# A convolution-and-MLP ranking tower on one core: the first level of the sum over rows, by adding DMA transfers issued from GpSimd

## Chip, core and metric

One NeuronCore of one Trainium2 chip. The metric is the device time of one execution in microseconds (us), the slowest core's; there is only one core. Engines are named as the profile names them: PE (TensorE), PEld (its weight load), DVE (VectorE), ACT (ScalarE), POOL (GpSimd), SP (SyncE, which issues most DMAs).

## What is computed

A batch of 512 rows picks 32 embeddings of 32 numbers each from 32 tables. Two layers of a compressed interaction network follow, then a small MLP. Cut to what matters:

```python
e = stack([tbl_h[ids[:, h]] for h in range(32)], axis=1)       # 512 x 32 x 32
x0 = prev = e
for W in (filter_0, filter_1):                                  # 32*32 -> 128, 32*128 -> 128
    z = einsum('bhd,bmd->bhmd', x0, prev).reshape(b, h * m, d)
    prev = relu(einsum('bpd,pn->bnd', z, W[0]))
    outs.append(prev)
r = sum(concatenate(outs, axis=1), axis=-1)                     # 512 x 256
h = concatenate([r, dense_ctx], axis=1)
h = relu(h @ W_top1 + b_top1); h = relu(h @ W_top2 + b_top2)
y = h @ W_top3
```

All of it in float32.

## The kernel before

The batch is cut into 4 tiles of 128 rows (t), and the 32 embedding columns into 8 groups of J = 4 columns (u). One group of one batch tile is a *unit*; there are 32 units, and everything is written as a software pipeline over them. Engines meet only through semaphores, and each engine's program is an order written out by hand.

Layer 2 dominates. In a unit PE makes 32 *steps* (q = 0 to 31; 4 columns j of 8 steps). A step is three matmuls of 128x512 into one of six PSUM banks y_ps (L463 to L465: high and low parts of a float32 split). A bank holds, for 4 of the 32 fields h, the product of cur with the filter of that field; it has to be multiplied by the per-row number x[:, u, j, h] and summed over h. The steps alternate between two engines (OWNERS, L35): ACT's ("S", L622) writes 4 scaled rows of 128 numbers into the tile `scaled`, DVE's ("V", L804) multiplies and adds into two of those rows. So per column a tile of 16 rows of 128 numbers is left, of which `scaled` holds 8 (two units of 4 columns), and these 16 rows have to be added up.

That is POOL's work, `add_up` (L339), called for a pair of columns, twice per unit, 64 times in all: 16 rows to 8, to 4, to 2 (L349, the sizes of TREES, L73), and the last addition into `sums` (L355). The first level is 2 tiles x 8 rows x 128 = 2048 numbers in each partition. POOL's program for a unit is: wait until the pair's steps are done (scaled_done from ACT, macs from DVE), four additions with a wait on pool_chain between them, then 3 or 4 gathers of table rows for the next batch tile (L323, in units 0 to 4 of the first three batch tiles), and the same for the second pair. In the very last pair POOL sums one column only; DVE reduces the other one itself (L812).

Who needs the sums: DVE's `finish` (L698: relu and addition into z2) of a unit stands at step AT_FINISH = 30 of the next unit, and ACT may overwrite a tile of `scaled` when the unit two back has been summed (the wait on sums_done, L617). At the end: POOL's last sum and DVE's L812, then `finish`, a reduction of z2 (L703), a transpose on PE (L479), and the MLP (L488 to L510).

Layer 1 of the next unit is interleaved: SP stores the transposed x (xt) to DRAM twice (L294) and loads it back spread over partitions, four a_rows loads (L301) and twelve b_rows loads (L311). ACT copies a_rows into PSUM (L524) at step 0, DVE multiplies it by b_rows in three parts at steps 2, 5 and 8 (L655, L651), and PE multiplies the result (L392, L395) between its steps, at 7, 9, 11, 13 and 18. PE's transpose of x for two units ahead (L382) stands at step 17, ACT's copy of it (L519) too. At the boundaries of batch tiles ACT also permutes the gathered rows into x (L535). The last unit has no layer 1 of a next unit in it.

Of the kernel before, what the change touches and what calls it, by code (L numbers as in the profile page):

```python
# [8 lines left out]
J = 4  # L9
UPT = COLS // J  # L10
# [43 lines left out]
def steps_of(who, q):  # L54
    if q < 0:
        return -sum(OWNER[i % STEPS] == who for i in range(q + 1, 0))
    return sum(OWNER[i % STEPS] == who for i in range(q + 1))
# [6 lines left out]
def tree(n):  # L64
    sizes = []
    while n > 2:
        sizes.append((n, n // 2))
        n -= n // 2
    return sizes
# [1 line left out]


TREES = [tree(o.count("S") * HB) for o in OWNERS]  # L73
LEVELS_PU = sum(len(x) for x in TREES)


def bank_before(q):
# [4 lines left out]
def tower(nc, ids, tables, w1a, w1b, w1s, f1, eye, dense_t, wt1, bt1, wt2, bt2, wt3, out):  # L82
    f32, f32r, i32 = mybir.dt.float32, mybir.dt.float32r, mybir.dt.int32
    bf16, u8 = mybir.dt.bfloat16, mybir.dt.uint8
    ALU, ACT, AX = mybir.AluOpType, mybir.ActivationFunctionType, mybir.AxisListType
    ctx = ExitStack()
    with ctx:
        def sb(name, shape, dt=f32):
            return ctx.enter_context(nc.sbuf_tensor(name, shape, dt))

        def sem(name):
            return ctx.enter_context(nc.semaphore(name))
# [4 lines left out]
        x = sb("x", [P, UPT, J, FIELDS])  # L97
# [16 lines left out]
        scaled = sb("scaled", [P, TR, ROWS, FEATS])  # L114
# [10 lines left out]
        first = raw_end + BATCH + MLP1  # L125
# [100 lines left out]
        y_ready = sem("y_ready")  # L226
        macs = sem("macs")
        scaled_done = sem("scaled_done")
        pool_chain = sem("pool_chain")
        sums_done = sem("sums_done")  # L230
        last_sum_done = sem("last_sum_done")
# [14 lines left out]
        def batch_tiles(engine, body):  # L246
            for t in range(BT):
                body(t, t == BT - 1)


        ids_ps = [y_flat[g] for g in range(len(PICKS))]
        picked_ps = [y_flat[len(PICKS) + g][:, 0:len(fields) * 3 * COLS].rearrange("p (i s d) -> p i s d", s=3, d=COLS)
                     for g, (_, fields) in enumerate(PICKS)]
        first_of = [sum(len(fields) for _, fields in PICKS[:g]) for g in range(len(PICKS))]
        steps_to = [sum(per for per, _ in PICKS[:g + 1]) for g in range(len(PICKS))]

        def turn(copy, c):

            j0 = x_twice[:, :, 0:FIELDS]
            offset, step = (0, 0) if c < 0 else (FIELDS // 2, 0) if c == LAST else (REP * c, 1)  # L260
            src = bass.AP(j0.tensor, j0.offset + offset, [list(j0.ap[0]), [2 * FIELDS, J], [step, REP], [1, FIELDS]])
            return copy(x_turned[:, c + 1, :, :].rearrange("p j (g f) -> p j g f", g=REP), src)
# [57 lines left out]
        @block.gpsimd  # L320
        def _(pool):
            def gather(h, ids_tile):
                pool.indirect_dma_start(  # L323
                    out=rows[:, h, :], out_offset=None, in_=tables[h],
                    in_offset=bass.IndirectOffsetOnAxis(ap=ids_tile[:, h:h + 1], axis=0)).then_inc(gathered, 16)

            at = 0
            for per in sorted({per for per, _ in PICKS}):
                nc.gpsimd.iota(row_of[:, at:at + per], [[1, per]], base=0, channel_multiplier=per).then_inc(rows_counted, 1)
                at += per  # L330
            pool.wait_ge(ids_in, 16)
            for h in FIRST_GATHERS:
                gather(h, ids_all[:, 0, :])
            nc.gpsimd.memset(sums[:, 1, :, :], 0.0).then_inc(sums_done, SUMS0)
            pool.wait_ge(doubled, 2)
            for c in range(CHUNKS - 1, CHUNKS + 1):
                turn(nc.gpsimd.tensor_copy, c).then_inc(turned[1], 1)

            def add_up(unit, u, pair, staged=None, tiles=2):  # L339
                if staged is not None:  # L340
                    pool.wait_ge(ids_staged, staged)
                last_step = (u * J + 2 * pair + tiles) * SPT - 1
                pool.wait_ge(scaled_done, (unit - u) * SCALED_PU + (SCALED0 + SUMS * steps_of("S", last_step)))
                pool.wait_ge(macs, (unit - u) * MACS_PU + (MAC0 + HB * steps_of("V", last_step)))
                first = (u % 2) * J + 2 * pair
                t = scaled[:, first:first + tiles, :, :]
                level = sum(len(x) for x in TREES[:pair])
                for n, half in TREES[pair]:
                    nc.gpsimd.tensor_tensor(t[:, :, 0:half, :], t[:, :, 0:half, :], t[:, :, n - half:n, :],  # L349
                                            ALU.add).then_inc(pool_chain, 1)  # L350
                    level += 1
                    pool.wait_ge(pool_chain, unit * LEVELS_PU + level)
                if pair == 0:
                    pool.wait_ge(finished, unit + 1)
                nc.gpsimd.tensor_tensor(sums[:, u % 2, 2 * pair:2 * pair + tiles, :], t[:, :, 0, :], t[:, :, 1, :],  # L355
                                        ALU.add).then_inc(sums_done, tiles)

            def body(t, last):
                h = 0
                for u in range(UPT):  # L360
                    unit = t * UPT + u
                    if u == 0 and not last:
                        pool.wait_ge(permuted, t * 2 + 4)
                        nc.gpsimd.tensor_copy(ids_next[:, :], ids_all[:, t + 1, :]).then_inc(ids_staged, 1)
                    for pair in range(2):
                        add_up(unit, u, pair, t + 1 if u == 0 and pair == 0 and not last else None,
                               tiles=1 if last and u == UPT - 1 and pair == 1 else 2)
                        if not last:
                            for _ in range(GATHERS[u] // 2):
                                gather(h, ids_next)  # L370
                                h += 1

            batch_tiles(pool, body)

        @block.tensor
# [267 lines left out]
        def _(dve):  # L643
# [14 lines left out]
            def first_product(c):  # L658
                dve.wait_ge(first_a, 1)
                dve.wait_ge(first_transposed, c + 3)  # L660
                dst = a_ps[:, :] if c == LAST else z[:, c, :]
                made = nc.vector.tensor_tensor(dst, y_flat[c], a_first[:, :], ALU.mult)
                if any(c == hi_c - 1 for _, hi_c in PARTS):
                    made.then_inc(products, 1)
# [195 lines left out]
```

## Time and profile before

| | |
|---|---|
| median of 3 runs | 898.37 us (897.87 to 898.62) |
| the profiled execution | 898.51 us, of which the span of the profile is 896.5 us |
| busy share PE / PEld / DVE / ACT / POOL | 96% / 73% / 87% / 74% / 78% |
| DMA engines, mean share of the two large queues | 23.3% (SP's), 1.5% (GpSimd's) |

The busy shares are means over a start of about 60 us, 32 units and a tail of about 20 us. A busy PE is not necessarily PE at its peak, as its instructions overlap. For every engine the question is what it waits for in one unit, and again at the end.

### The profile page before, as it was taken

To read this page: it belongs to the slowest core of one execution; us is meant where nothing else is said; L and a number is where in the kernel's file an instruction comes from. 1 tells how busy PE (TensorE), PEld (TensorE's weight loads), DVE (VectorE), ACT (ScalarE), POOL (GpSimd) and SP (SyncE) were. 2 spreads that over 40 slices of the span, in tenths; PEclk is the share of its full clock that TensorE was granted. 3 is DMA by queue.
4 is the path that set the end of the run, shared out by engine and by line. 5 is a ranking of instruction groups with operands and counts; after the bars stand their busy time and mean duration, and the time that the engine had idled before them with its cause. 6 is when DMAs were issued, how large, how long until landed. Compare 5 with 4: busy or idle time off the path is not lost.

```text
span 896.5 us, 14027 instructions
## 1 busy us (share of the span) xinstructions
PE 862.7 (96%) x3574; PEld 653.3 (73%) x3574; DVE 780.1 (87%) x2345; ACT 666.6 (74%) x2224; POOL 694.9 (78%) x384
## 2 busy tenths in 40 slices
PE   2599999999999999999999999999999999999998
PEld 1367777777777777777777777777777777777784
DVE  4979988889998888899988888998888988988883
ACT  4557777777788777778787777778777778787783
POOL 6408899998777999999667899998876677666782
PEclk9999999999999999999999999999999999999999
DMA  7222322222222212233222122322211222222000
GB/s 191 85 75 80 83 79 60 49 65 72 77 77 80 77 42 55 74 80 79 77 74 61 43 69 75 80 82 79 72 40 50 70 78 76 78 77 60 18 1 0
DMA packets 48909, 61.41 MB, mean 68 GB/s; under 512 B 11301, under 2 KB 23361, under 8 KB 48834
## 3 DMA queue, kind: packets, MB, share of 16 engines
q1 hardware_dynamic: 44866, 58.39, 23.3%
q0 software_dynamic: 3712, 1.91, 1.5%
q8 instruction: 28, 0.46, 0.2%
q14 instruction: 47, 0.39, 0.1%
q10 hardware_dynamic: 256, 0.26, 0.1%
HBM read 56.46 MB, written 4.07 MB: 68 GB/s over the span
## 4 chain that ended last, share of the span: by engine, by line
PE 90%; DVE 6%; SPq 1%; issue 1%; DMA 1%; ACT 1%; DVEq 0%; ACTq 0%
PE y_ps L463 25%; PE y_ps L465 25%; PE y_ps L464 25%; PE cur_ps L392 13%; DVE scaled L804 2%; SPq L270 1%; DMA f0s<-w1s 1%; DVE z L698 1%; PE cur_ps L395 1%; DVE scaled L738 1%; PE y_ps L505 1%; DVE sums L812 0%; PE y_ps L424 0%; DVE z L655 0%; PE a_ps L382 0%
## 5 line engine op out<-in xcount | busy, mean ns | idle before, releaser
L622 ACT ACTIVATE scaled<-y_ps,x 128x128 f32<-128x128 f32 x2048 | 586.7, 375 | 161.7 <-PE y_ps L465 158.1
L804 DVE SCALAR_TENSOR_TENSOR scaled<-y_ps,x,scaled 128x128 f32<-128x128 f32 x2048 | 564.5, 343 | 84.2 <-PE y_ps L465 78.7
L349 POOL TENSOR_TENSOR scaled<-scaled 128x2048 f32<-128x2048 f32 (+2 forms) x192 | 532.0, 2771 | 119.6 <-DVE scaled L804 90.5
L463 PE MATMUL y_ps<-f_hi,cur_hi 128*128 128x512 f32 x1024 | 452.2, 442 | 1.6 <-DVE cur_lo L674 1.6
L465 PE MATMUL y_ps<-f_hi,cur_lo 128*128 128x512 f32 x1024 | 400.0, 391 | 0.0
L464 PE MATMUL y_ps<-f_lo,cur_hi 128*128 128x512 f32 x1024 | 399.8, 390 | 0.0
L463 PEld LDWEIGHTS y_ps<-f_hi,cur_hi 128*128 128x128 f32 x1024 | 192.3, 188 | 70.7 <-DVE scaled L804 30.8
L464 PEld LDWEIGHTS y_ps<-f_lo,cur_hi 128*128 128x128 f32 x1024 | 192.4, 188 | 64.8 <-issue 29.8
L465 PEld LDWEIGHTS y_ps<-f_hi,cur_lo 128*128 128x128 f32 x1024 | 192.2, 188 | 41.2
L392 PE MATMUL cur_ps<-z,f 128*128 128x512 f32 x256 | 131.4, 596 | 1.7 <-DVE z L655 1.0
L323 POOL DMA_INDIRECT rows<-tbl,ids_next x96 | 91.1, 949 | 27.0 <-issue 18.5
L655 DVE TENSOR_TENSOR z<-a_ps,b_rows 128x1024 f32<-128x1024 f32 x62 | 75.2, 1212 | 0.0
L392 PEld LDWEIGHTS cur_ps<-z,f 128*128 128x128 f32 x256 | 47.2, 190 | 17.5 <-issue 8.5
L355 POOL TENSOR_TENSOR sums<-scaled 128x256 f32<-128x256 f32 x64 | 46.9, 733 | 8.8
L528 ACT CAST zp<-a_ps 128x512 fp32r<-128x512 f32 x32 | 18.8, 587 | 26.4 <-DVE a_ps L651 23.7
L698 DVE SCALAR_TENSOR_TENSOR z<-sums,z 128x512 f32<-128x512 f32 x29 | 28.6, 985 | 0.1
L323 POOL DMA_INDIRECT rows<-tbl,ids_all x20 | 19.1, 957 | 7.9 <-issue 5.8
L674 DVE SCALAR_TENSOR_TENSOR cur_lo<-cur_ps,cur_hi 128x512 fp32r<-128x512 f32 x32 | 21.8, 683 | 2.2 <-ACT cur_hi L532 2.2
L669 DVE TENSOR_TENSOR zp<-a_ps,zp 64x512 fp32r<-64x512 f32 x32 | 22.2, 694 | 1.6 <-ACT zp L528 0.7
L651 DVE TENSOR_TENSOR a_ps<-a_ps,b_rows 128x512 f32<-128x512 f32 x31 | 21.4, 691 | 0.0
L532 ACT ACTIVATE cur_hi<-cur_ps 128x512 fp32r<-128x512 f32 x32 | 19.7, 615 | 2.3 <-PE cur_ps L395 2.3
L738 DVE TENSOR_SCALAR scaled<-y_ps,row_of_f 125x512 bf16<-125x512 f32 x26 | 17.5, 744 | 2.5 <-PE y_ps L402 1.6
(85 smaller groups left out, 223.3 us busy)
## 6 DMA issues: line engine op xcount, KB each, us to landing
b_rows<-xt_dram SPq DMA_DIRECT2D x248, 128.0 KB, 2.6
a_rows<-xt_dram SPq DMA_DIRECT2D x124, 64.0 KB, 1.9
b_rows<-xt_dram SPq DMA_DIRECT2D x124, 64.0 KB
xt_dram<-xt SPq DMA_DIRECT2D x62, 64.0 KB
rows<-tbl,ids_next POOLq DMA_INDIRECT x96
wt_sb<-wt SPq DMA_DIRECT2D x2, 512.0 KB, 9.6
scaled<-tbl SPq DMA_DIRECT2D x8, 125.0 KB
scaled<-tbl SPq DMA_DIRECT2D x4, 156.2 KB
```

The costliest lines, as they stand in the source:

```text
L323: pool.indirect_dma_start(out=rows[:, h, :], out_offset=None, in_=tables[h], in_offset=bass.IndirectOffsetOnAxis(ap=ids_tile[:, h:h + 1], ...
L349: nc.gpsimd.tensor_tensor(t[:, :, 0:half, :], t[:, :, 0:half, :], t[:, :, n - half:n, :], ALU.add).then_inc(pool_chain, 1)
L355: nc.gpsimd.tensor_tensor(sums[:, u % 2, 2 * pair:2 * pair + tiles, :], t[:, :, 0, :], t[:, :, 1, :], ALU.add).then_inc(sums_done, tiles)
L392: nc.tensor.matmul(cur_ps[:, :], f0[:, c, :], z[:, c, :], start=(c == 0), stop=False)
L463: nc.tensor.matmul(bank, hi, f1_hi[:, cols], start=True, stop=False)
L464: nc.tensor.matmul(bank, hi, f1_lo[:, cols], start=False, stop=False)
L465: nc.tensor.matmul(bank, lo, f1_hi[:, cols], start=False, stop=True).then_inc(y_ready, 1)
L622: mul = nc.scalar.mul(scaled[:, (u % 2) * J + j, row + r, :], y_ps[step % YB][:, r, :], x[:, u, j, h:h + 1])
L655: nc.vector.tensor_tensor(z[:, lo_c:hi_c, :], a, b_rows[:, lo_c:hi_c, :], ALU.mult).then_inc(products, 1)
L698: nc.vector.scalar_tensor_tensor(z2[:, :, :], sums[:, parity, :, :], 0.0, z2[:, :, :], ALU.max, ALU.add).then_inc(finished, 1)
L738: nc.vector.tensor_scalar(one_hot[0:PV, n % RING, 0:size], ids_ps[g][0:PV, 0:size], row_of_f[0:PV, row:row + 1], None, ALU.is_equal).then_ ...
L804: nc.vector.scalar_tensor_tensor(a, y_ps[step % YB][:, r, :], x[:, u, j, h:h + 1], a, ALU.mult, ALU.add).then_inc(macs, 1)
```

## The change

The first of the three levels on L349 is no longer an instruction of POOL. `begin_sum` waits for the pair as before and then issues, from POOL's own queue, one DMA that adds rows 8 to 15 of each tile to rows 0 to 7 in place (accumulate with ADD, SBUF to SBUF). `add_up` then waits for its completion (halves_added) and does the two remaining levels and the last addition. The gathers stand between the two. The count of pool_chain falls accordingly.

```diff
-LEVELS_PU = sum(len(x) for x in TREES)
+LEVELS_PU = sum(len(x) - 1 for x in TREES)
...
-            def add_up(unit, u, pair, staged=None, tiles=2):
+            def tiles_of(u, pair, tiles):
+                first = (u % 2) * J + 2 * pair
+                return scaled[:, first:first + tiles, :, :]
+
+            def begin_sum(unit, u, pair, staged=None, tiles=2):
                 if staged is not None:
                     pool.wait_ge(ids_staged, staged)
                 last_step = (u * J + 2 * pair + tiles) * SPT - 1
                 pool.wait_ge(scaled_done, ...)
                 pool.wait_ge(macs, ...)
-                first = (u % 2) * J + 2 * pair
-                t = scaled[:, first:first + tiles, :, :]
-                level = sum(len(x) for x in TREES[:pair])
-                for n, half in TREES[pair]:
+                t = tiles_of(u, pair, tiles)
+                n, half = TREES[pair][0]
+                pool.dma_start(t[:, :, 0:half, :], t[:, :, n - half:n, :], accum_op=ALU.add).then_inc(halves_added, 16)
+
+            def add_up(unit, u, pair, tiles=2):
+                t = tiles_of(u, pair, tiles)
+                pool.wait_ge(halves_added, (unit * 2 + pair + 1) * 16)
+                level = sum(len(x) - 1 for x in TREES[:pair])
+                for n, half in TREES[pair][1:]:
                     nc.gpsimd.tensor_tensor(t[:, :, 0:half, :], t[:, :, 0:half, :], t[:, :, n - half:n, :],
                                             ALU.add).then_inc(pool_chain, 1)
...
                     for pair in range(2):
-                        add_up(unit, u, pair, t + 1 if u == 0 and pair == 0 and not last else None,
-                               tiles=1 if last and u == UPT - 1 and pair == 1 else 2)
+                        tiles = 1 if last and u == UPT - 1 and pair == 1 else 2
+                        begin_sum(unit, u, pair, t + 1 if u == 0 and pair == 0 and not last else None, tiles)
                         if not last:
                             for _ in range(GATHERS[u] // 2):
                                 gather(h, ids_next)
                                 h += 1
+                        add_up(unit, u, pair, tiles)
```

## Rows read from the trace of the kernel before

**Rows 1.** The page: busy us (share) and instructions per engine; the chain that ended last.
```profile
PE 862.7 (96%) x3574; PEld 653.3 (73%) x3574; DVE 780.1 (87%) x2345; ACT 666.6 (74%) x2224; POOL 694.9 (78%) x384
...
PE 90%; DVE 6%; SPq 1%; issue 1%; DMA 1%; ACT 1%; DVEq 0%; ACTq 0%
```
**Rows 2.** One line's instructions, min/median/max ns, first and last start: whole span; 750 to 800.
```profile
L382 PE MATMUL a_ps<-ident,x x30: 270/270/273, 67.8 to 817.7; 128*128 128x128 f32 x30
...
L382 PE MATMUL a_ps<-ident,x x2: 270/270/270, 766.3 to 792.0; 128*128 128x128 f32 x2
```
**Rows 3.** Waits: engine, line, releaser, us in total, times, longest.
```profile
POOL scaled L349 <- DVE scaled L804: 90.5, 22, 13.0
```
**Rows 4.** Groups by form: shapes xcount, busy us, mean ns, idle before and releasers.
```profile
L349 POOL TENSOR_TENSOR scaled<-scaled 128x2048 f32<-128x2048 f32 x63 | 290.7, 4614 | 109.6 <-DVE scaled L804 90.5 <-ACT scaled L622 18.6
...
L349 POOL TENSOR_TENSOR scaled<-scaled 128x1024 f32<-128x1024 f32 x64 | 154.2, 2409 | 4.9
...
L323 POOL DMA_INDIRECT rows<-tbl,ids_next x96 | 91.1, 949 | 27.0 <-issue 18.5 <-DVE scaled L804 4.9
L349 POOL TENSOR_TENSOR scaled<-scaled 128x512 f32<-128x512 f32 x64 | 86.4, 1350 | 5.0
...
L355 POOL TENSOR_TENSOR sums<-scaled 128x256 f32<-128x256 f32 x63 | 46.4, 737 | 8.7
L698 DVE SCALAR_TENSOR_TENSOR z<-sums,z 128x512 f32<-128x512 f32 x29 | 28.6, 985 | 0.1
```
**Rows 5.** Timeline of POOL (start us, us): the first pair, then three stretches near the end.
```profile
68.62 8.48 POOL L349 TENSOR_TENSOR scaled<-scaled 128x2048 f32<-128x2048 f32 x3 [13.02 <-DVE scaled L804]
...
818.44 8.46 POOL L349 TENSOR_TENSOR scaled<-scaled 128x2048 f32<-128x2048 f32 x3 [4.84 <-DVE scaled L804]
...
844.12 8.46 POOL L349 TENSOR_TENSOR scaled<-scaled 128x2048 f32<-128x2048 f32 x3 [4.84 <-DVE scaled L804]
...
856.52 8.47 POOL L349 TENSOR_TENSOR scaled<-scaled 128x2048 f32<-128x2048 f32 x3 [3.08 <-DVE scaled L804]
...
866.24 8.46 POOL L349 TENSOR_TENSOR scaled<-scaled 128x2048 f32<-128x2048 f32 x3 [0.37 <-DVE scaled L804]
874.83 0.73 POOL L355 TENSOR_TENSOR sums<-scaled 128x256 f32<-128x256 f32 x1
875.52 5.07 POOL L349 TENSOR_TENSOR scaled<-scaled 128x1024 f32<-128x1024 f32 x3
880.68 0.46 POOL L355 TENSOR_TENSOR sums<-scaled 128x128 f32<-128x128 f32 x1
```
**Rows 6.** Timeline of DVE: a batch tile boundary, and the tail.
```profile
414.36 2.04 DVE L698 SCALAR_TENSOR_TENSOR z<-sums,z 128x512 f32<-128x512 f32 x1
...
877.71 3.73 DVE L812 TENSOR_REDUCE sums<-scaled 128x128 f32<-128x2048 f32 x1 [0.46 <-DVE scaled L804]
881.54 0.69 DVE L698 SCALAR_TENSOR_TENSOR z<-sums,z 128x512 f32<-128x512 f32 x1
```
**Rows 7.** Timeline of PE in the tail.
```profile
883.35 0.33 PE L479 MATMUL a_ps<-ident,z_all 128*128 128x128 f32 x1 [0.28 <-DVE z_all L703]
```
**Rows 8.** The page's DMA issues: engine op xcount, KB each, median us to landing.
```profile
b_rows<-xt_dram SPq DMA_DIRECT2D x248, 128.0 KB, 2.6
a_rows<-xt_dram SPq DMA_DIRECT2D x124, 64.0 KB, 1.9
```
**Rows 9.** DMA traffic: 8 to 30 us in 40 slices, and 826 to 831 us.
```profile
GB/s 129 132 129 127 129 129 134 121 138 143 182 368 355 263 240 236 268 335 290 296 287 296 300 384 379 368 356 166 140 114 128 125 186 333 406 359 384 379 174 110
...
DMA packets 739, 1.16 MB, mean 233 GB/s; under 512 B 171, under 2 KB 171, under 8 KB 739
```
**Rows 10.** Timeline of SP's queue, 812 to 845 us.
```profile
819.31 1.08 SPq L294 DMA_DIRECT2D xt_dram<-xt  x2
822.51 1.70 SPq L301 DMA_DIRECT2D a_rows<-xt_dram  x4
```
**Rows 11.** Timeline of ACT, 826 to 836 us.
```profile
828.75 0.61 ACT L524 COPY a_ps<-a_rows 128x512 f32<-128x512 f32 x1
```

More of the change, by code:

```diff
@@ L228, in tower @@
         scaled_done = sem("scaled_done")
+        halves_added = sem("halves_added")
         pool_chain = sem("pool_chain")
```

## The prediction

> **What bounds the kernel now.** I read the busy shares first. PE is busy for 96% of the span, against 78% for POOL, and it is PE and not POOL that also carries the chain that ended last, with 90% [rows 1]. Then I looked at the pace of a unit. The transpose on L382 comes once per unit; two neighbours stand 25.7 us apart in the last batch tile, and the thirty of them average (817.7 - 67.8) / 29 = 25.86 us [rows 2], so that the batch tile boundaries and all other disturbances together cost 29 x 0.16 = 4.6 us.
>
> POOL is a side engine there. It waits 90.5 us for DVE's last multiply-adds of a pair [rows 3]. A pair of columns is ready every half unit, so the mean pace is 25.86 / 2 = 12.93 us, and POOL needs 4.61 + 2.41 + 1.35 + 0.74 = 9.1 us for the four levels of one pair [rows 4]. Who needs the sums is late too: DVE reads them at step 30 of the next unit, and ACT overwrites the tiles two units on.
>
> The end is different. There POOL is nearly on the path [rows 5]. Without look-ahead the last unit is shorter: its first pair comes 9.72 us after the pair ahead (856.52 to 866.24) instead of 12.9. POOL ends the last pair at 880.68 + 0.46 = 881.14; DVE's own reduction of the last column ends at 877.71 + 3.73 = 881.44 and the finish follows at 881.54 [rows 6]. PE takes up the transpose of that result at 883.35, after waiting 0.28 us for DVE [rows 7]. So anything that brings POOL's last sum in later than 881.5 goes straight into the time.
>
> **The change part by part.** It removes 63 level-one adds of 4.61 us, and the one over a single tile of about 2.41 us [rows 4]: 290.7 + 2.4 = 293 us of POOL. Since POOL waits for its input in steady state, none of this is on the path there.
>
> It adds 64 accumulating DMAs of 128 partitions x 2 tiles x 4 KB = 1.05 MB (the last one half of it), and a wait for each ahead of the next levels. Call A the time from the DMA instruction's start to the landing. The DMA's wait stands ahead of levels two and three, the final add, and the next pair's DMA: POOL never has two in flight. So a pair now occupies POOL for T = A + (875.56 - 866.24) - 4.61 = A + 4.71 us, instead of 9.32 us [rows 5]. The gathers move from behind the sum to between DMA and wait; the four of a pair take 4 x 0.95 = 3.8 us [rows 4], hidden in the wait while A is above 0.95 + 3.8 = 4.8 us.
>
> A has three parts, none shown by the trace of before for this kind of DMA. Issue: a gather occupies POOL 0.95 us [rows 4]; the new one describes 256 rows instead of 128, so 0.95 to 1.9 us. Fixed latency: a 64 KB load lands in 1.9 us [rows 8], of which some 0.3 is data: 1.6 us. Data: the best slices of the startup move 384 GB/s [rows 9], 2.7 us for 1.05 MB if the add is free; if each result also costs a read of the destination, twice that, 5.5 us. At the mean rate of a stretch full of b_rows loads, 233 GB/s [rows 9], it is 4.5 us, and 9.0 us doubled. Hence A is between 0.95 + 1.6 + 2.7 = 5.2 and 1.9 + 1.6 + 9.0 = 12.5 us. I take 0.95 + 1.6 + 5.5 = 8.0 us, because the read of the destination is work that must pass the same 16 engines, and because the new DMAs mostly run while the loads are not running. For the last, half-sized one: 0.95 + 1.6 + 2.7 = 5.3 us (3.9 at the low end, 8.0 at the high one).
>
> The Trainium skill, Collectives: The Full Stack, section The bandwidth ceiling, says that a reducing transfer needs two source reads and so gets half of about 31 GB/s per engine. As an estimate from that page, 65.5 KB per engine at 15.5 GB/s is 4.2 us, A would be 6.8 us, and the sum below would come out 3 us lower.
>
> Steady state: T = 8.0 + 4.71 = 12.7 us is just inside the mean pace of 12.93, so nothing is late in mid-kernel. Single pairs come a little sooner (844.12 to 856.52 is 12.4 us) and then start a few tenths late [rows 5]; where a pair comes later than the mean, that is made good.
>
> The tail: from 844.12 four pairs follow each other. With T = 12.7, the pair of 856.52 starts at 856.8, unit 31's first at 869.5 (now 866.24), the last at 882.2. Its DMA takes 5.3 and its remaining levels (881.14 - 875.52) - 2.41 = 3.2 us [rows 4, 5]: 890.7 us. That replaces 881.5 as the time of the finish: +9.2 us. For T under 12.4 the general form is 2A + A(last) - 12.4, so +1.9 us with A = 5.2.
>
> Everything else is at nothing: the work that hides the DMAs' traffic is the loads' own slack, and what it costs if that is used up is the second rival. ACT and DVE get no work more.
>
> The sum: the profiled execution took 898.51 us with a span of 896.5; the median of the runs is 898.37, so both bases agree within 0.15 us. 898.5 + 9.2 = **907.7 us**.
>
> **The rivals.**
> *A growing backlog* (slower, far). If A is above 12.93 - 4.71 = 8.2 us, which is only 0.2 above my value, T exceeds the pace and POOL becomes the bound: from the first pair at 68.62 [rows 5] it runs 63 T, then the last pair. With A = 8.8: 68.6 + 63 x 13.51 + 5.4 + 3.2 = 928.3 against 881.5, so +47, 945 us. With A = 9.3, about 977; with 12.5, about 1180. For it: 256 rows to describe, loads running beside. Against it: the half-idle DMA engines. Chance 0.24.
>
> *The loads come late* (slower). One of SP's two stores of xt per unit begins to be issued at 819.31, 0.9 us after a pair's add began at 818.44, and both must land before the a_rows loads at 822.51 [rows 5, 10]. They could wait behind the whole new DMA on the shared engines, so the loads may come 0 to 5.5 us late. Cover: a_rows lands at 822.51 + 1.70 + 1.9 = 826.1 and ACT copies it at 828.75 [rows 8, 10, 11], so 2.6 us are free, and the b_rows loads, issued next and landing in 2.6 us each, shift by as much. Beyond that PE pays in each of 31 units: 5.5 us late would be 31 x 2.9 = 90, 988 us. It decides at 2.6. Against it: the DMA's first microsecond is issue, so the store may get ahead. Chance 0.08.
>
> *No change*. If the add rides along at 384 GB/s and A = 5.2, the tail pays 1.9 us. The boundary gain of the next rival returns up to 1.8: 898.6 us. Chance 0.12. The Trainium skill, DMA: Bandwidth & Descriptors, section Anatomy of one DMA, fits a GpSimd-issued DMA with 2.0 us plus bytes at 436 GB/s. As an estimate from that page, A would be 4.4 and 3.2 us, 2 x 4.4 + 3.2 - 12.4 is below nothing, and the tail would not move.
>
> *Faster*. DVE's finish L698 takes 0.69 us in the tail but 2.04 us at 414.36, beside POOL's adds, and 28.6 us for 29 where 29 x 0.69 = 20.0 [rows 4, 6]. The 2.04 us is at a batch tile boundary, where ACT's permute makes the unit tight. Of the 4.6 us that all disturbances cost together, I give it 3 x 0.6 = 1.8 us, half of the 1.35 us of stretch at each of three boundaries rounded down: 896.7 us. It decides only where 2A + A(last) is under 12.4 + 1.8, nearer to nothing than my rows put it. The Trainium skill, SBUF - State Buffer, section Who interferes with whom, says that a DVE instruction with two SBUF inputs contends with a GpSimd one that reads SBUF. The trace agrees, by L698's 2.04 us: it reads sums and z2. Chance 0.05.
>
> *It doesn't do what it says*: the generator cuts the transfer into small pieces or issuing costs GpSimd more than the 4.61 us saved. Then A is above 9.3 and the time above 980 us. Chance 0.03.
>
> **How the numbers follow.** The forecast, A between 5.3 and 8.2 with the loss in the tail alone, has 0.48; its own range is 900.5 to 909. Range: down to 898.5 takes in the case of no change in part; up to 980 it takes in the backlog to A = 9.3 and the late loads. What is left out is the faster half of the small cases and A above 9.3, about 2 in 10. About 0.2%, 1.8 us, is what a measurement of this kernel can tell from no change. Slower 0.48 + 0.24 + 0.08 + 0.03 = 0.83, same 0.12, faster 0.05.
>
> **What would show it.** Right: POOL's busy time falls by near 293 us less the 64 issues, the adds of 2.41 us start some 8 us after the DMA instruction, transposes still stand 25.7 us apart, and POOL's last add ends near 890 with PE waiting some 9 us ahead of its last transpose of z2. A backlog would show as POOL never waiting for scaled and ACT waiting for sums; late loads as DVE or ACT waiting for b_rows or a_rows; no change as a landing within 5 us. A wrong A makes the prediction wrong first.

## The result, and the profile after

The changed kernel takes 982.5 us in the median (978.1 to 995.0), the kernel before 898.5 us beside it: a ratio of 1.092, with a 95% interval of 1.089 to 1.095. Ratios compare fast runs alone, and a run over 1.5% above the fastest of its kernel counts as slow, here that of 995.0 us (the median of the other three is 980.8). The profiled execution took 980.8 us, its span is 978.7 us. That is 84 us more, where 9.2 us had been forecast, and 2.5 us outside the range. The change moves L382 to L394, L294 to L295, L301 to L302, L311 to L312, L524 to L536, L622 to L634, L655 to L667, L349 to L360, L698 to L710 and L479 to L491.

The page of the changed kernel: busy shares, DMA queues, two groups, and DMA issues (KB each, us from issue to landing; for the DMAs of POOL, too).

```profile
PE 889.2 (91%) x3574; PEld 657.1 (67%) x3574; DVE 777.7 (79%) x2345; ACT 657.6 (67%) x2224; POOL 483.6 (49%) x384
...
q0 software_dynamic: 20992, 68.50, 39.0%
q1 hardware_dynamic: 44866, 58.39, 22.0%
...
L353 POOL DMA_DIRECT2D scaled<-scaled x64 | 80.0, 1250 | 45.4 <-ACT scaled L634 36.4
...
scaled<-scaled POOLq DMA_DIRECT2D x63, 1024.0 KB, 8.9
b_rows<-xt_dram SPq DMA_DIRECT2D x248, 128.0 KB, 3.3
a_rows<-xt_dram SPq DMA_DIRECT2D x124, 64.0 KB, 5.1
```

Against [rows 1], POOL lost 211 us of work, about the 293 of adds less the 80 of issues, and PE's share fell from 96% to 91%. Against [rows 8], the loads land later: a_rows after 5.1 us instead of 1.9, b_rows after 3.3 instead of 2.6. The waits tell who passes it on (engine, line, releaser: us in total, times, longest), and the transposes tell how much it makes per unit (their first and last start):

```profile
POOL scaled L360 <- DMA scaled<-scaled: 360.4, 64, 9.1
...
ACT a_ps L536 <- DMA a_rows<-xt_dram: 66.8, 30, 4.4
...
POOL scaled L353 <- ACT scaled L634: 36.4, 11, 13.5
...
PE cur_ps L404 <- DVE z L667: 28.3, 30, 1.9
...
PE a_ps L491 <- DVE z_all L715: 10.8, 1, 10.8
```
```profile
L394 PE MATMUL a_ps<-ident,x x30: 270/270/301, 66.5 to 886.2; 128*128 128x128 f32 x30
```

A unit is (886.2 - 66.5) / 29 = 28.27 us long, where [rows 2] gave 25.86: 29 x 2.4 = 70 us are lost inside the loop. The stretch behind the last transpose is 92.5 us instead of 78.8, so 14 us more: PE now waits 10.8 us, not 0.28 [rows 7], for the last sums, and the rest is told below.

Not all of the 70 us is waiting. Here are the two loops, first of the kernel before, then of the changed one (us, then busy us of PE, PEld, DVE, ACT, POOL, the granted clock, DMA share and GB/s):

```profile
67.00:818.00 751.00, 749.25 (x3082) 573.26 (x3080) 675.05 (x2071) 579.43 (x1983) 619.61 (x330) 1.00 0.26 69
```
```profile
66.00:886.00 820.00, 773.01 (x3077) 576.05 (x3076) 671.76 (x2067) 570.21 (x1980) 424.95 (x329) 0.98 0.65 137
```

PE is busy for 24 us more on the same work, and its granted clock averages 0.98 where it was 1.00. The clock is lowest, 0.95, where PE is least busy (88.5 of the 100 us from 300 to 400), so part of that stretch was at 1.2 GHz. About a third of the loop's loss thus shows as matmuls that take longer, and two thirds as waits. How much of the third is the clock is not shown.

So where did the 70 us come from? Two timelines of the changed kernel show it: POOL's, and SP's queue, over the same stretch (start us, us).

```profile
419.15 1.32 POOL L353 DMA_DIRECT2D scaled<-scaled  x1 [0.67 <-ACT scaled L634]
...
449.00 1.33 POOL L353 DMA_DIRECT2D scaled<-scaled  x1 [2.24 <-ACT scaled L634]
...
462.73 1.22 POOL L353 DMA_DIRECT2D scaled<-scaled  x1
470.64 3.77 POOL L360 TENSOR_TENSOR scaled<-scaled 128x1024 f32<-128x1024 f32 x2 [6.70 <-DMA scaled<-scaled]
...
475.23 1.20 POOL L353 DMA_DIRECT2D scaled<-scaled  x1
485.51 3.75 POOL L360 TENSOR_TENSOR scaled<-scaled 128x1024 f32<-128x1024 f32 x2 [9.08 <-DMA scaled<-scaled]
...
927.25 1.21 POOL L353 DMA_DIRECT2D scaled<-scaled  x1
936.94 3.76 POOL L360 TENSOR_TENSOR scaled<-scaled 128x1024 f32<-128x1024 f32 x2 [8.48 <-DMA scaled<-scaled]
```
```profile
419.60 1.08 SPq L295 DMA_DIRECT2D xt_dram<-xt  x2
428.73 1.70 SPq L302 DMA_DIRECT2D a_rows<-xt_dram  x4
430.47 6.96 SPq L312 DMA_DIRECT2D b_rows<-xt_dram  x12
448.48 1.08 SPq L295 DMA_DIRECT2D xt_dram<-xt  x2
451.72 4.34 SPq L302 DMA_DIRECT2D a_rows<-xt_dram  x4
456.10 6.05 SPq L312 DMA_DIRECT2D b_rows<-xt_dram  x12
```

At 419.15 POOL begins to issue its DMA 0.45 us ahead of SP's store, and the store has landed only at 428.73: 9.1 us, where it took 3.2 us before [rows 10]. At 449.00 POOL is 0.5 us behind the store, and the store is as quick as ever, 3.2 us; now the a_rows loads, which need 4.34 us to be issued instead of 1.70, are the slowed ones. Half a microsecond decides which it is. Over all 31 stores the trace says the same: of the nine that were late, POOL had begun its DMA between 0.45 us ahead of the store and 0.02 us behind it, and of the 22 others all but one had it later than that.

And the landing: with no load beside it the first add follows the DMA's start by 470.64 - 462.73 = 7.9 us; beside the loads by 10.3 (485.51 - 475.23). The second number isn't the loads alone, though. At 927.25 no load is left in the kernel, and yet it takes 9.7 us; why is not shown. In the mean it is 9.1 us for the first pair of a unit and 8.7 for the second. With the 4.7 us of the other levels a pair takes 12.6 to 15 us, 13.6 in the mean, against a pace of 12.9. So POOL is mostly behind: of its 45.4 us of idle time ahead of L353, 13.5 are ahead of the very first pair, which leaves 32 us in all the rest.

So two mechanisms stand side by side, both of which the prediction had as rivals. Theory L is that the loads come late; theory W is that POOL's serial wait for each landing sets the pace.

### The profile page after: what moved, and what is told of

The parts are those of the page before. It is cut to its first block and busy times, and to the rows that moved or that the text cites. A ratio compares the mean times of both kernels' runs of the same rounds, so it can differ in the third digit from the quotient of the medians.

```text
span 978.7 us, 14027 instructions
## 1 busy us (share of the span) xinstructions
PE 889.2 (91%) x3574; PEld 657.1 (67%) x3574; DVE 777.7 (79%) x2345; ACT 657.6 (67%) x2224; POOL 483.6 (49%) x384
## 5 line engine op out<-in xcount | busy, mean ns | idle before, releaser
L634 ACT ACTIVATE scaled<-y_ps,x 128x128 f32<-128x128 f32 x2048 | 575.3, 385 | 147.1 <-PE y_ps L477 145.0
L475 PE MATMUL y_ps<-f_hi,cur_hi 128*128 128x512 f32 x1024 | 460.8, 450 | 20.0 <-ACT scaled L634 15.7
L360 POOL TENSOR_TENSOR scaled<-scaled 128x512 f32<-128x512 f32 (+1 forms) x128 | 238.1, 1860 | 365.4 <-DMA scaled<-scaled 360.4
L476 PEld LDWEIGHTS y_ps<-f_lo,cur_hi 128*128 128x128 f32 x1024 | 194.6, 190 | 65.6 <-issue 31.3
L404 PE MATMUL cur_ps<-z,f 128*128 128x512 f32 x256 | 138.1, 623 | 28.4 <-DVE z L667 28.3
L324 POOL DMA_INDIRECT rows<-tbl,ids_next x96 | 95.8, 998 | 29.1 <-issue 29.1
L353 POOL DMA_DIRECT2D scaled<-scaled x64 | 80.0, 1250 | 45.4 <-ACT scaled L634 36.4
L667 DVE TENSOR_TENSOR z<-a_ps,b_rows 128x1024 f32<-128x1024 f32 x62 | 75.6, 1219 | 12.1 <-DMA b_rows<-xt_dram 11.8
L536 ACT COPY a_ps<-a_rows 128x512 f32<-128x512 f32 x31 | 18.3, 591 | 66.8 <-DMA a_rows<-xt_dram 66.8
L710 DVE SCALAR_TENSOR_TENSOR z<-sums,z 128x512 f32<-128x512 f32 x29 | 26.9, 929 | 10.7 <-POOL sums L366 10.7
```

The source lines that it names most:

```text
L324: pool.indirect_dma_start(out=rows[:, h, :], out_offset=None, in_=tables[h], in_offset=bass.IndirectOffsetOnAxis(ap=ids_tile[:, h:h + 1], ...
L353: pool.dma_start(t[:, :, 0:half, :], t[:, :, n - half:n, :], accum_op=ALU.add).then_inc(halves_added, 16)
L404: nc.tensor.matmul(cur_ps[:, :], f0[:, c, :], z[:, c, :], start=(c == 0), stop=False)
L475: nc.tensor.matmul(bank, hi, f1_hi[:, cols], start=True, stop=False)
L476: nc.tensor.matmul(bank, hi, f1_lo[:, cols], start=False, stop=False)
L634: mul = nc.scalar.mul(scaled[:, (u % 2) * J + j, row + r, :], y_ps[step % YB][:, r, :], x[:, u, j, h:h + 1])
```

## The experiments

**Is it the traffic or the wait?** The first run keeps every DMA, but on a spare tile, and waits only for the one before; the second keeps the whole computation and puts the wait one pair later.

```diff
-pool.dma_start(t[:, :, 0:half, :], t[:, :, n - half:n, :], accum_op=ALU.add).then_inc(halves_added, 16)
+pool.wait_ge(halves_added, (unit * 2 + pair) * 16)
+pool.dma_start(spare_t[:, :, 0:half, :], spare_t[:, :, n - half:n, :], accum_op=ALU.add).then_inc(...)
...
-pool.wait_ge(halves_added, (unit * 2 + pair + 1) * 16)       # in add_up
```


> The same 64 accumulating DMAs of 1 MB, issued at the same places, but from a spare tile onto itself, and POOL does not wait for the one just issued, only for the one before it. Levels two and three then run over rows 0 to 7 as they stand, so the sum leaves out rows 8 to 15 of each tile: that part of the computation is missing and the time is read without it. The traffic stays, the serial wait is gone (POOL then has about 1.3 + 4.9 = 6 us per pair). Theory L (the loads come late because they share the DMA engines with the new traffic): the units stay near 28.2 us, a_rows still lands about 5 us after issue, and the time is 960 to 972, as only the 10 us at the tail go. Theory W (POOL's wait for each landing makes a pair 14.1 us long, and POOL paces the kernel): the units return to 25.9 us and the time is 898 to 903.

```diff
 begin_sum(unit, u, pair, ...)
+if begun:
+    add_up(*begun.pop())          # the pair before; a semaphore for each of the two pairs
+begun.append((unit, u, pair, tiles))
 ...                               # gathers
-add_up(unit, u, pair, tiles)
```


> The whole computation. POOL issues the DMA of a pair and only then adds up the pair before it, so that a landing of 9 us has a whole half unit to happen in, and two DMAs may be in flight. Theory L: traffic unchanged, so units near 28 us and 960 to 975. Theory W: POOL then needs about 6 us per pair plus gathers, no backlog, units of 25.9 us; the tail costs up to 9 us, so 900 to 908.

Measured: 1045.0 us, and 1051.3 in the faster of two runs (the other took 1071.7). W as the only cause is refuted, since without the serial wait the kernel is slower by over 60 us, not faster. L had the direction, and was over 70 us short. SP's and DVE's waits in the first of the two:

```profile
SPq L304 <- DMA xt_dram<-xt: 168.4, 31, 8.4
```
```profile
DVE z L673 <- DMA b_rows<-xt_dram: 98.2, 35, 6.0
```

In the kernel before, SP waits 66.9 us at the same instruction, in the changed one 118.6:

```profile
SPq L301 <- DMA xt_dram<-xt: 66.9, 31, 2.6
```
```profile
SPq L302 <- DMA xt_dram<-xt: 118.6, 31, 8.5
```

At its own DVE waits 11.8 us for b_rows in the changed kernel, against 98.2 in the first of these runs. A chain that is 6 us late has its b_rows loads run into the DMA of the second pair as well, which is what L's price left out.

**Which of the two DMAs of a unit?** Only one pair takes the DMA, POOL sums the other at all levels.

```diff
 # begin_sum, second pair only (first pair only: pair != 0)
+if pair != 1:
+    return
...
 # add_up
+by_dma = pair == 1
+if by_dma:
+    pool.wait_ge(halves_added, (unit + 1) * 16)
+for n, half in TREES[pair][1 if by_dma else 0:]:
```


> The whole computation, with the DMA for the second pair of a unit only; the first pair is summed by POOL at all levels. The second pair's DMA is issued when step 31 is done, when SP's store and a_rows loads for the unit are over and only the last b_rows loads run. Theory L: little collides, units of 25.9 to 26.3 us, 900 to 912. Theory W: a pair is 14 us and the next 9.3, mean 11.7, under the pace of 12.9, so also no backlog: 900 to 906. Alone it does not decide; it does together with the run that keeps the first pair.

> The whole computation, with the DMA for the first pair of a unit only, issued when step 15 is done, just ahead of SP's store of xt and the a_rows loads. Theory L: the loads are as late as in the changed kernel, ACT waits for a_rows by over 2 us per unit, and the time is 950 to 970 although half of the added traffic is gone. Theory W: the same mean of 11.7 us per pair as with the second pair only, no backlog, 900 to 906.

Measured: 904.5 us (ratio 1.007, 1.0045 to 1.009) with the second pair, 992.5 us with the first. The same number of DMAs, the same bytes and the same mean load on POOL lie 88 us apart, and the one with the first pair only is slower than the changed kernel, which has twice the traffic. SP's waits and the transposes with the second pair, then SP's and DVE's waits with the first:

```profile
SPq L302 <- DMA xt_dram<-xt: 64.1, 31, 2.4
```
```profile
L398 PE MATMUL a_ps<-ident,x x30: 270/270/270, 67.1 to 817.0; 128*128 128x128 f32 x30
```
```profile
SPq L302 <- DMA xt_dram<-xt: 199.5, 31, 8.5
```
```profile
DVE z L671 <- DMA b_rows<-xt_dram: 13.4, 28, 1.2
```

The second pair's DMA starts when the loads are nearly through, and units stay at (817.0 - 67.1) / 29 = 25.86 us. The first pair's is ready just ahead of the store. There POOL waits 122.2 us for its pairs, ahead of its DMAs, so it doesn't set the pace: these 94 us are L's and not W's, in a kernel that computes everything (with the lower clock that came along, 0.978 in the mean). And as no second burst follows, the b_rows loads are hardly waited for.

**Holding the first pair back.** The DMA is issued after the store has landed, or as soon as xt has been copied, at the event that also releases the store.

```diff
 # begin_sum, first pair only
+if unit + 2 < UNITS:
+    pool.wait_ge(xt_stored, (unit + 2) * 32)     # or: pool.wait_ge(xt_ready, unit + 2)
```


> The whole computation, the DMA for the first pair only, issued once SP's two stores of xt have landed. Theory L in its narrow form (the store's 512-byte pieces come through one at a time between 4 KB pieces that take 350 ns each, and everything behind it is late): the store is safe, the a_rows and b_rows loads now share the engines with the DMA but their pieces are fewer and larger; 915 to 940. Theory L in its wide form (any overlap with the loads costs as much): 970 to 1000. Theory W: 900 to 906.

> The whole computation, the DMA for the first pair only, held back by some 1.2 us until ACT has copied xt, so that SP's store and POOL's DMA are released by the same event. GpSimd needs over 1 us to issue, SP 0.5 us. Narrow theory L: the store's pieces get onto the engines first and land within some 3 us; only the a_rows and b_rows loads overlap; 905 to 935. If it is the overlap as such and not who is first, 970 to 1000, as with the first pair unheld.

Measured: 1000.0 and 951.6 us. The narrow form of L failed: with the store safe (its wait is 63.2 us in all), the b_rows loads land after 6.2 us and PE waits for their products; no time is won. Released together, the store is always first, it is the a_rows loads that take 6.0 us, and still 53 us are lost. DMA issues in the two runs:

```profile
b_rows<-xt_dram SPq DMA_DIRECT2D x248, 128.0 KB, 6.2
```
```profile
b_rows<-xt_dram SPq DMA_DIRECT2D x248, 128.0 KB, 3.6
a_rows<-xt_dram SPq DMA_DIRECT2D x124, 64.0 KB, 6.0
```

So neither of the two later places bears a full burst either. The starved store is one case of it.

**What makes the burst long?** A plain copy in place of the add, and half of the bytes by DMA.

```diff
-pool.dma_start(t[:, :, 0:half, :], t[:, :, n - half:n, :], accum_op=ALU.add).then_inc(halves_added, 16)
+pool.dma_start(t[:, :, 0:half, :], t[:, :, n - half:n, :]).then_inc(halves_added, 16)
```


> The changed kernel with a plain copy in the place of the accumulating DMA, so rows 0 to 7 are overwritten by rows 8 to 15 instead of added to: this part of the sum is wrong, the time is read without it. If the read of the destination is what makes a 4 KB piece take 350 ns, pieces take about 170 ns, the landing comes after some 5.2 us instead of 7.9, the burst is 2.7 us, about what the loads can bear (2.6), and the time is 902 to 915. If the cost is of the GpSimd-issued DMA as such, pieces and time stay: 350 ns and 980.

```diff
+pool.dma_start(t[:, 0:1, 0:half, :], t[:, 0:1, n - half:n, :], accum_op=ALU.add).then_inc(halves_added, 16)
...
+nc.gpsimd.tensor_tensor(t[:, 1:2, 0:half, :], t[:, 1:2, 0:half, :], t[:, 1:2, n - half:n, :], ALU.add)
```


> The whole computation; in each pair the DMA adds one of the two tiles (512 KB) and POOL the other. Both pairs, same places as the changed kernel. Theory L: the burst is half as long, 2.7 us, the store is late by up to that, the cover is 2.6 us: 900 to 912. Theory W: POOL's pair is 5.3 + 2.4 + 4.7 = 12.4 us or less, under the pace: 900 to 905. If every burst costs the same whatever its size: above 950.

Measured: 915.2 and 913.0 us, each just outside what was expected, with units of about 26.4 and 26.3 us. The queue's row for the copy (packets, MB, share of 16 engines) shows what the add costs, and behind it the changed kernel's row from 914 to 924 us, where one adding DMA of 256 pieces of 4 KB runs alone:

```profile
q0 software_dynamic: 20992, 68.50, 22.0%
```
```profile
q0 software_dynamic: 272, 1.05, 58.3%
```

The same 68.5 MB (the gathers, the same in both, are in them) occupy 22.0% of 16 engines over 913.8 us, 3217 engine-us, where the adding DMAs occupy 39.0% over 978.7 us, 6107. The add moves each byte at 1 / 1.9 of the copy's rate. Alone, 58.3% of 10 us is 5.8 us on each of 16 engines, so a 4 KB piece takes 0.36 us.

Halving the burst, either way, takes away all but 15 to 17 us of the 84. Two things changed at once in both runs, though. The store is still late in 27 and 28 of 31 units, but by 3 us (6.2 us in the mean from its issue to the first a_rows load, against 3.3 before), and POOL's pair has come under the pace: with the copy it takes some 5.9 + 4.7 = 10.6 us. So they agree with a cover of about 2.6 us for the loads, of which a whole burst is over twice, and they don't tell L from W.

**What does POOL's pace cost by itself?** No adding DMA at all; POOL is held by an extra addition.

```diff
+rows_held = 8 if unit >= UNITS - UPT or GATHERS[u] == 0 else 1
+nc.gpsimd.tensor_tensor(spare[:, 0:tiles, 0:rows_held, :], spare[:, 0:tiles, 0:rows_held, :],
+                        spare[:, 0:tiles, 8:8 + rows_held, :], ALU.add)
```


> No adding DMA at all: POOL does the first level itself and is then held by a further addition on a spare tile, 4.6 us where the pair has no gathers and about 0.5 us where it has, so that a pair takes about 14 us as in the changed kernel. It shows what POOL's pace costs by itself, without traffic. Theory W: 31 units of about 28 us, 965 to 980, the changed kernel's time. Theory L alone says nothing against a cost here, since 14 us is above the pace of 12.9, but it says that a_rows lands in 1.9 us and that ACT waits for PE and for sums, not for a_rows.

Measured: 983.3 us, by chance the changed kernel's own time. The transposes, POOL's first level and the extra addition, and DVE's finish; then the changed kernel's finish:

```profile
L397 PE MATMUL a_ps<-ident,x x30: 270/270/275, 67.7 to 877.5; 128*128 128x128 f32 x30
...
L363 POOL TENSOR_TENSOR scaled<-scaled 128x2048 f32<-128x2048 f32 x63 | 295.0, 4683 | 0.0
...
L359 POOL TENSOR_TENSOR spare<-spare 128x2048 f32<-128x2048 f32 x33 | 152.0, 4605 | 0.0
...
L713 DVE SCALAR_TENSOR_TENSOR z<-sums,z 128x512 f32<-128x512 f32 x29 | 94.7, 3265 | 14.7 <-POOL sums L369 14.7
```
```profile
L710 DVE SCALAR_TENSOR_TENSOR z<-sums,z 128x512 f32<-128x512 f32 x29 | 26.9, 929 | 10.7 <-POOL sums L366 10.7
```

Units are (877.5 - 67.7) / 29 = 27.9 us long, twice a pair of 13.96, the loads are on time, and PE waits 19.1 us in the tail. The run has a side effect: beside a POOL that adds all the time, DVE's finish takes 3265 ns instead of 929. It isn't what sets the pace, since behind the first pair POOL has next to no wait for its pairs left (0.0 us ahead of both groups), and a DVE that held everything up would make POOL wait. So a POOL pair of 14 us is enough for 60 of the 70 us in the loop, and the tail, with some 25 us more than before, makes up the rest; the traffic is enough for more than all of it. They don't add up: both at once give 982 us.

**Why they don't.** SP's timeline lets one count the stores of the 31 units that were overtaken as at 419.60, those with over 6 us from the store's issue to the first a_rows load, in the kernels with whole bursts:

| kernel | overtaken of 31 | time, us |
|---|---|---|
| before; second pair only | 0; 0 | 898; 904.5 |
| changed | 9 | 982.5 |
| traffic only | 19 | 1045.0 |
| two in flight | 20 | 1051.3 |
| first pair only | 24 | 992.5 |

The count doesn't give the time by itself: with the first pair only it is the largest, but there no second burst meets the loads. The changed kernel has the fewest of those with both pairs. My reading is that a POOL that has fallen behind issues its first-pair DMA after the store and so spares it. This can be tried by making POOL faster with the traffic unchanged:

```diff
-for n, half in TREES[pair][1:]:
+for n, half in TREES[pair][2:]:
```


> The changed kernel with POOL's second level (2.4 us per pair) left out, so that rows 4 to 7 of each tile are missing from the sum: that part of the computation is left out. The traffic is unchanged, POOL's pair falls from about 14 to 11.6 us, below the pace of 12.9. Theory W (POOL's pair length sets the time): 910 to 930. Theory L with phase (a POOL that is behind issues the DMA after the store and spares it; one that is in time issues it 0.4 us ahead of the store in every unit and starves it): slower than the changed kernel's 982, 1000 to 1060, although POOL does less work.

Measured: 1026.9 us in the faster of two runs; the other, which the profile shows, took 1048.4. With 2.4 us less for POOL to do in each pair the kernel takes 46 us more than the 980.8 of the changed one. In the profiled run POOL's DMA starts 0.35 us or more ahead of the store in 18 units, where it did in 7 of the changed kernel; 20 of 31 stores are overtaken, and SP waits 177.4 us for them instead of 118.6:

```profile
SPq L302 <- DMA xt_dram<-xt: 177.4, 31, 8.5
```

**The tail.** With the second pair only, the loop was as fast as before; 6 us remained. POOL makes the last unit alone, then the last two.

```diff
-if pair != 1:
+if pair != 1 or unit == UNITS - 1:               # then: unit >= UNITS - 2
     return
```


> The whole computation, the DMA for the second pair of each unit except the last, whose sums POOL makes alone. The run with the second pair everywhere took 904.5 us with units of 25.86 us on average, as before the change, so its 6 us should be the tail. Then this run is at 898.4 plus or minus 0.5: no worse and no better than the kernel before. If relief for DVE's finish at the batch tile boundaries counts, 896.5 to 898.

> The whole computation, the DMA for the second pair of each unit except the last two. With only the last unit left to POOL the time was 903.7 us: its trace has the second pair of unit 30 from 857.11 to 870.2, and the two pairs behind it end 3.2 us later than before. If that queue is all, this run is at 898.2 to 899.5. If the remaining 5 us are a cost of the DMAs inside the loop, it stays above 901.

Measured: 903.7 us (ratio 1.0054, 1.0040 to 1.0067) and 898.65 us (1.0002, 0.9992 to 1.0011). The first expectation was wrong: leaving out the last DMA alone brings nearly nothing. POOL's timeline of that run shows the queue that is left:

```profile
857.11 1.22 POOL L355 DMA_DIRECT2D scaled<-scaled  x1 [2.85 <-DVE scaled L820]
865.54 3.77 POOL L364 TENSOR_TENSOR scaled<-scaled 128x1024 f32<-128x1024 f32 x2 [7.22 <-DMA scaled<-scaled]
869.45 0.73 POOL L370 TENSOR_TENSOR sums<-scaled 128x256 f32<-128x256 f32 x1
870.15 8.76 POOL L364 TENSOR_TENSOR scaled<-scaled 128x2048 f32<-128x2048 f32 x3
...
884.33 0.45 POOL L370 TENSOR_TENSOR sums<-scaled 128x128 f32<-128x128 f32 x1
```

The DMA of 857.11 lands after 8.4 us, and the pair behind it starts at 870.15 instead of 866.24 [rows 5], so the last sum ends at 884.8 instead of 881.1. With that DMA left out too, the tail and the time are those of before. This is also the answer on a gain: 30 of the 64 first levels are off POOL here, and nothing is won.

## Why the prediction was wrong

**The bound, right.** PE paced the kernel before, and POOL's 293 us were off the path. The run without the last two DMAs has 30 first levels fewer on POOL and is at 1.0002; no run was faster than the kernel before.

**The DMA's own time, right where it is alone.** Forecast 8.0 us, of which 5.5 for moving everything twice; measured 7.9 (462.73 to 470.64), with 5.8 us on the engines, and the add costs 1.9 times a copy. The issue is 1.25 us, the rest a little less than thought. It isn't a constant, though: 8.2 us in the mean with the second pair only, and 9.7 once with no load beside it. The Trainium skill, Collectives: The Full Stack, section The bandwidth ceiling, has a reducing transfer at half the rate because of its two reads; the trace agrees with the half, by 1.9, but the 6.8 us in all that were estimated from it were too short. The estimate of 4.4 us from the Trainium skill, DMA: Bandwidth & Descriptors, section Anatomy of one DMA, is not met: 7.9 us is the measured number.

**The step that failed: "the new DMAs mostly run while the loads are not running".** It chose 8.0 us as the value for all pairs, and with it a T of 12.7 us "just inside the mean pace of 12.93". The order of the steps says otherwise: the first pair is ready after step 15, the store follows the transpose of step 17. Half of the DMAs ran exactly beside the store and the loads. The landing took 9.1 us in the mean for these, and 8.7 for the second pairs, 17 of whose 31 were over the 8.2 us that the pace allows, so T was 13.6 us instead of 12.7. A margin of 0.2 us had been all that stood between the two cases. And the overlap did the second thing too that the sum had at nothing: it made the loads late. That the range ended at 980, 2.5 us short, is of no weight beside this: the sum had nothing for the loop, which lost 70 us.

**The tail, right in mechanism.** Forecast +9.2 us by a queue of pairs behind each other; PE's wait there grew by 10.5 us. The size is in part luck, as POOL came into the tail behind already. The tail runs show that queue, DMA by DMA. The MLP behind it took some 2 us more still, with the clock down: the granted clock averages 0.82 between 944 and 963 us, where PE is busy for 8.3 of 19 us, and 0.76 after it, so part of both stretches was at 1.2 GHz. The kernel before has 1.00 there. The table's columns are us, then busy us of PE, PEld, DVE, ACT, POOL, the clock, DMA share and GB/s:

```profile
944.00:963.00 19.00, 8.29 (x28) 4.60 (x26) 7.85 (x12) 1.68 (x6) 7.57 (x7) 0.82 0.41 76
963.00:977.00 14.00, 13.12 (x29) 5.82 (x29) 0.03 (x1) 4.47 (x8) 0.00 (x0) 0.76 0.00 0
```

**The backlog rival, right in price.** It gave 977 us for a landing of 9.3 us; POOL held at 14 us per pair gave 983 without any traffic. Its sign in the trace came half true: POOL hardly waits for scaled, but no wait of ACT is put down to the sums. Its chance of 0.24 was too low for a margin of 0.2 us in 12.9.

**The late loads, right in cover, wrong in chance.** The cover of 2.6 us, and 5.5 us of delay: the overtaken store is 5.9 us late, and bursts of half the length, with the store 3 us late, cost 15 to 17 us. What kept it at 0.08 was the step "the DMA's first microsecond is issue, so the store may get ahead". It does not when POOL is 0.4 us ahead of it, and the 0.9 us in the prediction's own rows had POOL further ahead than that; and where the store does get ahead, the a_rows loads take the delay (951.6 us). The price of 90 us for all units late fits the first pair alone (94 us, 24 of 31 stores late) and was too small with both pairs: the traffic alone costs 147 us. And the 988 us that it gave lay outside a range that was said to take the late loads in.

**The combination, not foreseen.** The rivals were priced as alternatives. They occurred together, and the run with the shorter pair agrees with the reading that the backlog took part of the late loads away (9 overtaken stores instead of 20).

**The relief of DVE's finish, not seen.** Its form takes 929 ns in the mean after, 985 before [rows 4]; no boundary became shorter (the longest unit is 26.5 us in the run with the second pair, 26.3 before).

What stays open: how the 84 us divide between the two. An estimate from the timeline gives a part of it: from its first DMA at 67.80 to its last sum's end at 961.25 POOL waits 32 us for its pairs, so with landings as they were and no wait at all it would end at 929, 48 us behind the 881 of before. That is the size of the backlog; but the loads made part of these landings longer, so the two aren't separate in it. No run has the changed kernel's phases with loads that could not be late. How much is the lower clock (0.979 in the mean of the changed kernel, 0.962 in the traffic run) rather than waiting was not separated either.

## What to carry to other kernels

Moving work from an engine that isn't the bottleneck to DMA is not free where a chain of small transfers, each waiting for the one before, shares the DMA engines. Put the burst's length (bytes at half the copy rate for an add) next to the slack of that chain, and put its start next to the step at which the chain starts: the same DMA half a unit later cost nothing in the loop. And when a forecast hangs on a margin of 0.2 us in 12.9, forecast the other side of it too.

## What was not expected of the hardware

Whether POOL's DMA begins 0.45 us ahead of two 64 KB stores or 0.5 us behind them decides whether they land in 9.1 us or in 3.2. An accumulating DMA of 1 MB within SBUF takes 7.9 to 8.4 us alone (once 9.7) and up to 10.3 in the stretch shown beside loads, at 1.9 times a copy's engine time. GpSimd is busy for 1.25 us in issuing it, 0.74 us for the copy. And a kernel became 46 us slower when its least busy engine had 2.4 us less to do per pair.
